# Contraction rows of a head at stride 8, and the first pair's queries filled from SBUF, in a two-layer kernel on eight cores

**Profile.** How to read it: one execution, slowest core, us unless ns; L and a number is a source line. 1 busy time by engine, 2 the same in 40 slices (tenths; PEclk the granted TensorE clock), 3 DMA queues, 4 the chain that set the end, 5 groups by cost and what they waited for, 6 DMA issues and landing times.

```text
span 268.4 us, 5114 instructions; the slowest of 8 cores (265.3 to 268.4 us)
## 1 busy us (share of the span) xinstructions
PE 239.0 (89%) x1837; PEld 117.0 (44%) x1837; DVE 183.4 (68%) x477; ACT 153.0 (57%) x290; POOL 98.3 (37%) x171
## 2 busy tenths in 40 slices
PE   6399499979989989898999989889996979999994
PEld 5366243521233332333333333233385467665683
DVE  5985634564469989898898989975384325586542
ACT  4467044153567778779877767666621375654530
POOL 5258889999998970000000000020000013232330
PEclk9689955565799999999999999999996899999999
DMA  5315444454458980000000000000000000000000
GB/s 128 85 50 100 72 65 76 61 73 65 65 109 240 288 262 0 2 0 4 0 2 0 2 2 1 2 1 0 2 0 0 2 0 0 4 0 0 2 4 20
DMA packets 11283, 12.02 MB, mean 45 GB/s; under 512 B 2001, under 2 KB 9882, under 8 KB 10874
## 3 DMA queue, kind: packets, MB, share of 16 engines
q1 hardware_dynamic: 9702, 10.98, 18.8%
q10 hardware_dynamic: 1556, 0.71, 1.5%
HBM read 6.70 MB, written 0.63 MB: 27 GB/s over the span
## 4 chain that ended last, share of the span: by engine, by line
PE 74%; DVE 11%; ACT 6%; DMA 4%; issue 4%; SPq 0%; DVEq 0%; ACTq 0%
PE ps L965 15%; PE ps L842 10%; PE ps L953 10%; PE ps L838 4%; PE ps L1468 4%; PE ps L1416 3%; PE ps L1442 3%; PE ps L1452 3%; DMA x_sb<-x_in 2%; PE ps L920 2%; PE ps L915 2%; PE ps L1409 2%; PE ps L932 2%; DMA qop<-q_heads 2%; PE ps L460 2%
## 5 line engine op out<-in xcount | busy, mean ns | idle before, releaser
L778 ACT ACTIVATE probs<-ps 128x656 f32<-128x656 f32 x128 | 87.9, 718 | 38.6 <-PE ps L953 37.5
L1121 DVE TENSOR_REDUCE tile_max<-ps 128x1 f32<-128x512 f32 x140 | 89.0, 685 | 18.4 <-PE ps L842 11.9
L965 PE MATMUL ps<-probs,arena 128*9 128x328 f32 x512 | 49.1, 456 | 0.5 <-ACT outT L763 0.4
L953 PE MATMUL ps<-qop,arena 50*128 50x328 bf16 x256 | 40.9, 315 | 2.4 <-DVE tile_max L1121 1.3
L842 PE MATMUL ps<-arena,qop 50*128 50x512 bf16 x128 | 30.5, 426 | 9.5 <-ACT qop L718 4.7
L1380 POOL TENSOR_TENSOR rot_x<-rot_x,rinv 128x408 f32<-128x408 f32 x16 | 13.9, 868 | 67.3 <-DVE rinv L1608 67.2
L953 PEld LDWEIGHTS ps<-qop,arena 50*128 50x128 bf16 x256 | 12.5, 93 | 46.5 <-ACT probs L778 25.4
L651 POOL TENSOR_TENSOR st_cos<-w_in,cos_t 128x264 f32<-128x264 f32 (+1 forms) x2 | 1.1, 532 | 75.6 <-DVE w_in L1191 75.6
L1538 ACT ACTIVATE rot_x<-rot_x,nmax 128x204 f32<-128x204 f32 x32 | 14.6, 457 | 14.0 <-DVE nmax L1602 14.0
L842 PEld LDWEIGHTS ps<-arena,qop 50*128 50x128 bf16 x128 | 8.0, 95 | 21.8 <-DVE tile_max L1121 9.0
L460 PE MATMUL ps<-ident 128*128 128x128 f32 x95 | 14.9, 329 | 2.3 <-POOL ident L549 2.3
(11 more groups left out here) (212 smaller groups left out, 390.7 us busy)
## 6 DMA issues: line engine op xcount, KB each, us to landing
arena<-partsK SPq DMA_DIRECT2D x42, 64.0 KB
wqkv_sb<-wqkv_in SPq DMA_DIRECT2D x1, 1536.0 KB, 8.7
w_in<-rot_x SPq DMA_DIRECT2D x2, 528.0 KB, 5.5
x_sb<-keep_in SPq DMA_DIRECT2D x1, 1056.0 KB, 10.6
x_sb<-x_in SPq DMA_DIRECT2D x4, 256.0 KB, 6.9
we_sb<-we_in SPq DMA_DIRECT2D x1, 512.0 KB
wout_sb<-wout_in SPq DMA_DIRECT2D x1, 512.0 KB, 5.8
W_sb<-W_in SPq DMA_DIRECT2D x2, 256.0 KB, 5.2
```

What stands on the lines that cost most here:

```text
L778: act.activation(probs[:, e % NPROBS, :, :], exp_ps[e % 2], ACT.Exp, scale=SC0).then_inc(probs_ready, 1)
L953: mm = pe.matmul(exp_ps[e % 2][:, g, :], kop[rows, p, P * kt:P * (kt + 1)], qop[rows, p, :], start=True, stop=True)
L965: mm = pe.matmul(av_ps[32 * j:32 * j + SUM, :], vst[:, KPS * kk + i, 2 * p + g, :], probs[:, (2 * s + i) % NPROBS, g, :], start=(kk == 0), ...
L1121: dve.tensor_reduce(to, ring(j), AX.X, ALU.max).then_inc(ring_drained, 1)
```

**Timings so far.**

| what | value |
|---|---|
| time, median of 2 runs | 269.6 us |
| the profiled execution, its own time | 270.47 us |
| its span on the slowest core | 268.4 us (cores: 265.3 to 268.4) |
| TensorE matmul busy | 239.0 us (89%) |
| VectorE busy | 183.4 us (68%) |
| ScalarE busy | 153.0 us (57%) |
| GpSimd busy | 98.3 us (37%) |
| mean granted TensorE clock, slowest core | 0.910 |
| chain that ended last | PE 74%, DVE 11%, ACT 6%, DMA 4%, issue 4% |

**Task.**

```python
x = L0_attn_x                                    # [1, 2048, 128]
xn = layernorm(x)
s = lru(xn)                                      # complex diagonal recurrence, 64 states
g = silu(mha(xn, 16 heads of 8, all 2048 keys) + top2_of_8_experts(xn))
x = x + s * g
xn = layernorm(x)
s = sparse_attn(xn, 16 heads of 64, window 16, 64 global tokens, causal)
g = silu(mlp(xn, 512))
x = x + s * g
```

**Change tried.**

- A head takes 64 rows: row 8d + n holds, for dimension d of the head, the maximum's rows (n = 0, 1) and the six part products (n = 2 to 7). One transfer moves one part product of a pair, from 16 partitions to 16 partitions at stride 8. The rows 0 and 1 of d > 0 are zero in `qop` (all of `qop` is zeroed), one in `kop`.
- The order of the products changes. The first pair's queries are filled from `partsQ` inside SBUF, part by part as each is ready; the first pair's keys too. The other pairs' queries go to DRAM as three transfers and come back as six, issued by ScalarE beside the scans.
- Two scans (t = 0 and 1, 2 and 3) are issued together, the same step of both one behind the other. Three V chunks instead of two are computed beside the scans.
- The gate's logits are a job of step 40, their exponential is in step 42, the choice of experts in step 44; before, all were ahead of the scans.
- The dummy transposes ahead of the q projection (10) and behind the scans (12) go; one bf16 matmul stands behind the scans.
- The turn of a pair stands behind the second group of the next pair's maxima, its rows are copied by ScalarE in the same step, and the loop runs one group further ahead (GAIN 2).

```diff
-Q_PART = [0, 0, 1, 1, 0, 2]
-K_PART = [2, 1, 1, 0, 0, 0]
+Q_PART = [0, 0, 1, 0, 1, 2]
+K_PART = [0, 1, 0, 2, 1, 0]
 NPROD = len(Q_PART)
-KR = NPROD * HD0
 SHIFT = 2
-KX = SHIFT + KR
+STRIDE = SHIFT + NPROD
+HALF_ROWS = STRIDE * HD0
+assert HALF_ROWS == 64
...
 SCAN_RING = 4
-TURN_LAG = 2
+TURN_LAG = 3
 GROUPS_PER_KC = 3
 BEFORE_TURN, LEAD = 1, 2
-GAIN = 1
+GAIN = 2
+TURN_AFTER = 2
...
 for _s, _job in [(2, ("u", -1, 0)), (3, ("u", 0, 0)), (4, ("u", 1, 0)), (5, ("u", 2, 0)), (6, ("u", 3, 0)),
-                 (44, ("combT", 0, 0)), (46, ("bias", 0, 0)),
+                 (40, ("logits", 0, 0)), (49, ("combT", 0, 0)), (51, ("bias", 0, 0)),
                  (NSTEP - 9, ("moe", 0, 0)), (NSTEP - 8, ("moe", 0, 1)), (NSTEP - 7, ("moe", 1, 0)), (NSTEP - 5, ("moe", 1, 1)),
...
         at += 1
-        if turns:
-            jobs.append(("turn", turns.pop(0), 0))
-        if at % per_pair == 0:
-            turns.append(at // per_pair)
+        if at % per_pair == TURN_AFTER and at > per_pair:
+            jobs.append(("turn", at // per_pair, 0))
...
         next_group()
-    pre, beside = len(jobs), []
+    pre, beside, last_group = len(jobs), [], 0
     for s in range(NSTEP):
...
             next_group()
-        if at == len(groups) and turns:
-            jobs.append(("turn", turns.pop(0), 0))
+        if at == len(groups) and ("turn", NP0 - 1, 0) not in jobs and s > last_group:
+            jobs.append(("turn", NP0 - 1, 0))
+        if at < len(groups):
+            last_group = s + 1
         beside.append(range(begin, len(jobs)))
...
-    q_heads = dram("q_heads", [H0, KR, NQ], BF16, kind="Internal")
+    q_heads = dram("q_heads", [3, 2 * HD0, NP0, NQ], BF16, kind="Internal")
...
                ("k", 0, 5, "dve"), ("xT", 2, 3, "act"), ("k", 1, 6, "dve"), ("xT", 3, 0, "act"), ("k", 2, 7, "dve"),
-               ("k", 3, 4, "dve"), ("logits", 0, 1, "dve"), ("v", 0, 2, "act"), ("v", 1, 3, "act")]
+               ("k", 3, 4, "dve"), ("v", 0, 3, "act")]
         FIRST_BESIDE = len(pre)
-        kinds = [("v", 2, 4), ("v", 3, 3)]
+        kinds = [("v", 1, 3), ("v", 2, 3), ("v", 3, 3)]
         pre += [(k, c, b, "act") for k, c, b in kinds]
-        beside_scan = {2 * n + 1: FIRST_BESIDE + n for n in range(len(kinds))}
+        beside_scan = {3 * n + 1: FIRST_BESIDE + n for n in range(len(kinds))}
         nth, seen = {}, {"act": 0, "dve": 0}
...
-        RUN = 2 * HD0
-        assert K_PART == [2, 1, 1, 0, 0, 0]
+        PAIR = 2 * HD0
+        def rows_of(n):
+            return slice(n, n + STRIDE * (PAIR - 1) + 1, STRIDE)
         NEAR = 6
-        DECAY_AT = 30
-        BUSY = [24, 10, 12, 49]
+        DECAY_AT = 32
+        GEXP_AT = 42
+        GATES_AT = 44
+        LEFT_AT = 6
+        BUSY = [24, 0, 1, 49]
...
             sp.wait_ge(consts_made, 1)
-            for g in range(2):
-                sp.dma_start(kop[64 * g:64 * g + SHIFT, :, :].rearrange("p a (r n) -> p (a r) n", n=CH),
-                             ones[:, :].unsqueeze(1).broadcast_to([SHIFT, NP0 * NC, CH])).then_inc(ones_loaded, 16)
+            for n in range(SHIFT):
+                sp.dma_start(kop[rows_of(n), :, :].rearrange("p a (r n) -> p (a r) n", n=CH),
+                             ones[:, :].unsqueeze(1).broadcast_to([PAIR, NP0 * NC, CH])).then_inc(ones_loaded, 16)
+            sp.wait_ge(qop_zeroed, 1)
             for part, ready in ((0, hi_done), (1, mid_done), (2, lo_done)):
...
                     if Q_PART[r] == part:
-                        rows = q_heads[:, RUN * (r // 2):RUN * (r // 2 + 1), :].rearrange("h (d i) n -> i h d n", i=2)
-                        sp.dma_start(rows[r % 2], partsQ[:, part, :]).then_inc(q_stored, 16)
-            def load_k(p, cols, loaded):
-                for g in range(2):
-                    heads, row = slice(HD0 * (2 * p + g), HD0 * (2 * p + g + 1)), 64 * g + SHIFT
-                    for slot in range(2):
-                        sp.dma_start(kop[row + RUN * slot:row + RUN * (slot + 1), p, cols],
-                                     partsK[heads, slot:slot + 2, cols]).then_inc(loaded, 16)
-                    sp.dma_start(kop[row + 2 * RUN:row + KR, p, cols],
-                                 partsK[heads, 2, cols].unsqueeze(1).broadcast_to([HD0, 2, cols.stop - cols.start]))\
-                      .then_inc(loaded, 16)
-            sp.wait_ge(lo_done, 1 + NC // 2)
-            load_k(0, slice(0, S // 2), k_loaded[0])
-            sp.wait_ge(lo_done, 1 + NC)
-            load_k(0, slice(S // 2, S), k_half_loaded)
+                        sp.dma_start(qop[rows_of(SHIFT + r), 0, :], partsQ[0:PAIR, part, :]).then_inc(q0_loaded, 16)
+            def load_k(p, cols, part, loaded):
+                for r in range(NPROD):
+                    if K_PART[r] == part:
+                        sp.dma_start(kop[rows_of(SHIFT + r), p, cols], partsK[PAIR * p:PAIR * (p + 1), 2 - part, cols])\
+                          .then_inc(loaded, 16)
+            for half, loaded in ((0, k_loaded[0]), (1, k_half_loaded)):
+                for part, ready in ((0, hi_done), (1, mid_done), (2, lo_done)):
+                    sp.wait_ge(ready, 1 + NC // 2 * (half + 1))
+                    load_k(0, slice(S // 2 * half, S // 2 * (half + 1)), part, loaded)
             for p in range(1, 3):
-                load_k(p, slice(0, S), k_loaded[p])
+                for part in range(3):
+                    load_k(p, slice(0, S), part, k_loaded[p])
             sp.dma_start(BT[:, :], BT_in).then_inc(rec_loaded, 16)
...
             for p in range(3, NP0):
-                load_k(p, slice(0, S), k_loaded[p])
+                for part in range(3):
+                    load_k(p, slice(0, S), part, k_loaded[p])
...
-            act.wait_ge(q_stored, NPROD * 16)
-            for g in range(2):
-                act.dma_start(qop[64 * g + SHIFT:64 * g + KX, :, :], q_heads.rearrange("(p g) r n -> g r p n", g=2)[g])\
-                   .then_inc(q_loaded, 16)
-            act.wait_ge(gexp_in, 1)
-            act.activation(gates[:, :, :], logits[:, :, :], ACT.Exp).then_inc(gexp_done, 1)
+            for part in range(3):
+                act.wait_ge(lo_done, 1)
+                act.dma_start(q_heads[part].rearrange("e p n -> p e n"), partsQ[:, part, :]).then_inc(q_stored, 16)
             act.wait_ge(vst_ones, 1)
             drain_v(0)
-            drain_v(1)
...
-            act.wait_ge(ring_drained, drains(job_index("turn_left", 0)))
-            for g in range(2):
-                act.dma_start(qop[64 * g:64 * g + SHIFT, :, LEFT:NQ],
-                              left_rows[:, :].rearrange("a (b g n) -> a b g n", g=2, n=NLEFT)[:, :, g, :])\
-                   .then_inc(left_loaded, 16)
+                if n == 0:
+                    act.wait_ge(q_stored, 3 * 16)
+                if n < NPROD:
+                    act.dma_start(qop[rows_of(SHIFT + n), 1:NP0, :], q_heads[Q_PART[n], :, 1:NP0, :]).then_inc(q_loaded, 16)
+                if n == LEFT_AT:
+                    act.wait_ge(ring_drained, drains(job_index("turn_left", 0)))
+                    for g in range(2):
+                        act.dma_start(qop[64 * g:64 * g + SHIFT, :, LEFT:NQ],
+                                      left_rows[:, :].rearrange("a (b g n) -> a b g n", g=2, n=NLEFT)[:, :, g, :])\
+                           .then_inc(left_loaded, 16)
+            act.activation(warm_col[:, :], prm[:, 0:1], ACT.Exp).then_inc(exp_warm, 1)
             copy_rows(job_index("turn", 0))
...
                     act.activation(probs[:, e % NPROBS, :, :], exp_ps[e % 2], ACT.Exp, scale=SC0).then_inc(probs_ready, 1)
-                    if e % 2 == 0:
-                        for j in BESIDE[s - 1] if s > 0 else ():
-                            if JOBS[j][0] == "turn":
-                                copy_rows(j)
-                        for j in BESIDE[s]:
-                            if JOBS[j][0] == "u":
-                                drain_u(j)
+                    for j in BESIDE[s]:
+                        if JOBS[j][0] == ("u", "turn")[e % 2]:
+                            (drain_u, copy_rows)[e % 2](j)
+                if s == GEXP_AT:
+                    act.wait_ge(gexp_in, 1)
+                    act.activation(gates[:, :, :], logits[:, :, :], ACT.Exp).then_inc(gexp_done, 1)
             drain_out(NP0 - 1)
...
+            def keep_warm(n):
+                for _ in range(n):
+                    mm = pe.matmul(ps[:, 4, :], ident_bf[:, :], partsK[:, 2, 0:CH], start=True, stop=True)
+                return mm
...
                 kind, p, at = JOBS[j]
-                ring_free(j)
+                if kind != "scan":
+                    ring_free(j)
                 if j + 1 < len(JOBS) and kind == "max" and UNITS[at][1] in (0, 2):
...
                 elif kind == "scan":
+                    half, t = SCANS[at]
+                    if t in (1, 3):
+                        return
+                    both = (at, at + 1) if t < 4 else (at,)
```

(92 more changed lines are left out.)

**Effect.** The kernel now needs 1.5% more time.

The kernel with the change takes 277.5 us in the median of 12 runs (272.3 to 281.3), the kernel before 270.2 us (11 runs). More of its runs than of the other's had cores at a lower clock; over the undisturbed runs the ratio is 1.0152, 95% interval 1.0108 to 1.0195. So the change makes the kernel 1.5% slower, about 4 us, where 257.5 us, 12 us less, was forecast.

What follows compares the result with a forecast made beforehand. The start and the TensorE-led pair loop were taken to bind: 269.6 - 5 (earlier scans) - 2 (paired scans) - 1 (dummies) - 3 (row copy) + 1 (gating) = 259.6, then 257.5 us with half the clock gain; range 249 to 264.5.

Steps and rivals of the forecast that it cites:

- story for the slow side: First pairs and loop: clock at half deep into the second pair gives back 8 us, VectorE stalls 5: 272; slower 0.04.
- the start: Up to the first pair's maxima: earlier scans 5 us, paired scans 2, dummies 1; first pair's turn near 44 us.
- the clock: Through most of the first pair: if the low clock returns earlier, 3 to 6 us less; half of that counted.
- the row copy: Pair loop: ScalarE copying in the same step saves about 0.5 us of TensorE's wait, seven times: 3 us.
- gating: Pair loop: about 3 us more VectorE work where it is busy 36 of 40 us; 1 us counted lost.
- the paired scans: Start: two scans overlap on the row halves, four pairs saving about 1 us each; 2 of 4 us counted.
- the dummies: Behind the scans: they cost 2.75 us; removal counted as 1 us, as the last drain hides the rest.
- The 64 contraction rows: Matmuls with 64 contraction rows: no cost, because the rows are streamed by columns.

**Why the prediction was wrong.**

**The main cause.** The change lets the loop run one group of maxima further ahead (GAIN 2 for 1), and this shifts the groups against the steps. Steps get 1 and 4 maxima in turn, where they got 2 and 3. With a ring of three PSUM banks between TensorE and VectorE four maxima in one step can't be buffered: TensorE idles 0.73 us every second step while VectorE reduces, and VectorE idles 0.5 to 0.7 us beside the step with one. A pair's period went from 15.20 to 17.12 us. With GAIN and the turn's place put back and all else of the change kept it was 14.42 us, and the kernel took 258.7 us, a ratio of 0.958 to the kernel before, where the change as it stands has 1.015. With GAIN 2 kept and only the groups reordered, so that steps again get 2 or 3, it took 260.2 us. With GAIN 2 alone, the kernel before went to 281.4 us. Between the profiled executions with 1 and 4 and with 2 and 3 maxima the span differs by 14.1 us (271.0 against 256.9): 2.7 us for each of three pairs, 2.2 and 1.2 us for the next two, 2.2 us behind the seventh pair's turn and 0.4 us ahead of the second pair's.

**The step that failed.** The prediction listed the loop's terms as ScalarE's copy of the maxima's rows in the same step (-3 us) and the experts' gating moved into the loop (+1 us), and gave none to the new order of the maxima; apart from these two the sum took the 15.2 us period of before as it was. In place of that nothing the runs show +2.7 us in an ordinary pair and 14.1 us in all. The diff held the number, and the profile of before held the warning: in the loop VectorE was busy 36 of 40 us and TensorE 37, so a step with four reductions (2.54 us) doesn't fit beside a step of 1.9 us. Its story for the slow side (a low clock, stalls from gating and from ill-placed turns) didn't name this either. The forecast of 257.5 us lies 1.2 us under the time with the loop's order put back. That closeness is partly luck: the start (10.5 us with its clock, against 8 and 2 for the clock) and the row copy (4.7 against 3) came out somewhat larger together, and gating (3.2 against 1) took it back, as follows.

**The start: right in sum, its terms off.** The prediction counted 8 us: 5 because the scans would begin near 27 us instead of 32.4, when the keys' transfers have left, 2 for the paired scans and 1 for the dummies; turn of the first pair near 44 us. Measured, the scans began at 28.9 us and the turn at 42.9 instead of 52.3 us, and the second pair's turn came 10.5 us earlier. So the scans began 3.5 us earlier, not 5: the last thing that they waited for was VectorE's reduction of the last "left" maximum, done at 28.7 us, and not a transfer. The stretch from there to the turn shrank by 5.9 us (19.9 to 14.0), not by 3, with the scans at full clock. TensorE's idle time before the scans fell from 3.49 to 0.88 us, and the granted clock over the scans was 1.00 (2.4 GHz) instead of 0.50 (1.2 GHz). The Trainium skill, "TensorE: Matmul & The Clock Gate", Part 1, says that throttled is the default and that activity releases it. The traces agree in part: the clock was low behind the long pause, but it then stayed at 0.50 for 16.6 us in which TensorE was busy 16.45 us, so activity alone didn't release it there, and the measurement decides. That the pause was the reason was not tried alone, nor was the 10.5 us split between the transfers, the paired scans, the clock and the gating that left the start.

**The first pair: on the slowest core the clock fell again.** The prediction hoped for 3 to 6 us from an earlier return of the clock and put 2 into the sum. On the slowest core the low stretch moved from 57 to 70 us to about 46 to 56 us (mean 0.55) behind the turn, where TensorE was busy 2.56 of 4 us. It is a little shorter, and the gain of the second turn over the first (10.5 against 9.4 us) is all that it brought. On five of the eight cores the clock stayed at 1.00 there, and their second turn came at 63.6 to 64.6 us, not 66.8; but the slowest core sets the time. With the same instructions up to that point, the profiled execution with the old loop order had the fall on three cores, and the one with the ranking left out as well on none; with the maxima regrouped it was on all eight. What decides it stays open.

**The row copy: right, undersized.** Forecast 3 us, about 0.5 for each of seven pairs. With the loop's order put back and the copy in the same step, the period was 14.42 us against 15.20, 0.78 us less, as long as TensorE's wait for ScalarE's copy before (six times, 4.7 us in all); in that run no matmul waits for the copy. The copy was not tried alone.

**Gating in the loop: wrong in size.** Forecast 1 us, argued from mean busy shares (36 and 37 of 40 us). With the ranking left out the kernel took 3.2 us less (255.5 against 258.7), and its pair 15.3 instead of 19.2 us on the slowest core, of which 2.5 us are the block itself and the rest the clock that fell behind it on five of eight cores. The choice of experts is one unbroken block of 2.7 us on the engine that empties the ring. Three banks hold 2 us of reductions at most (3 x 0.69), so TensorE stops (2.45 us), on all eight cores; on five of them it comes back at half clock, on three at full. In the kernel as changed this pair took 3.3 us more than its neighbours on the slowest core, 2.6 us more where the clock stayed at 1.00.

**The 64 contraction rows: right, no cost.** Two maxima matmuls on the two row halves took 0.39 us with 50 rows and 0.39 us with 64, both at full clock. The Trainium skill, "TensorEngine Tiling (Array Packing)", Performance Considerations, warns that tiling speeds up TensorE but not the emptying of PSUM. The traces agree: 0.39 us to fill two banks, 1.28 us to reduce them.

**What to carry to other kernels.**

When a small ring of buffers stands between two engines that are both about 90% busy, count the units of work that each step hands over, not the mean: 2 and 3 for each two steps left TensorE busy 14.3 of 14.4 us, 1 and 4 cost 2.7 us in 17, with the same totals. Any constant that shifts one sequence against another (a lead, a lag) changes that count, so print the job list of some steps before and after and compare it. A block of work on the engine that empties the ring can cost nearly its whole length, though the ring buffers some of it: here a block of 2.7 us with three banks ahead of it cost 2.5 us, and more where the clock fell. Putting it where that engine has no reductions left, or cutting it into pieces, are ways out that were not tried here. And look at all cores before a clock is blamed on a pause: the same pause left three of eight at full speed.

**What the runs showed of the hardware.**

- On all eight cores the scans ran at granted clock 1.00 behind a pause of 0.87 or 0.88 us (the kernel as changed), and with the clock down behind one of 2.9 to 3.9 us (before; mean 0.50 to 0.62 from 34 to 48 us). On the slowest core it kept 0.50 while TensorE was busy 16.45 of 16.6 us (32.4 to 49 us, before). A busy TensorE alone didn't bring the clock back in that stretch.
- A pause of 2.45 us in the middle of the loop, with the matmuls around it dense, was followed on five of eight cores by matmuls at half clock (eight in 1.28 us instead of 0.74) for about 3 us, and on three by none. In the kernel as changed the pause was 2.52 us and the clock fell on two of eight.
- Key transfers of 64 KB on 16 partitions each, six for a pair, were all issued by 50.4 us; with eight source partitions in each, the last was issued at 74.6 us. The DMA share was about 0.64 (46 to 56 us) against 0.46 (42 to 75 us). No key transfer stands in the chain that ended last of either kernel.
